# Masked attention over a history: whole-step transposes on VectorE, half of the score choice and the relu on ScalarE

### What is the reference?

```
# target (2048, 64), history (2048, 200, 64), mask (2048, 1, 200) of 0 and 1, the four weights 64 x 128 or 128 x 64
Q = target @ W_q;  K = history @ W_k;  V = history @ W_v        # per batch row b, position l
scores = einsum('ba,bla->bl', Q, K) / sqrt(128)
attention = relu(scores * mask)
out = einsum('bl,bla->ba', attention, V) @ W_o + target
```

### What was edited?

VectorE transposes both halves of load steps 0 to 2 in one instruction (`turn_step`); step 3 stays in halves. ScalarE no longer spreads the mask over the two candidates but converts it once. Of the scores, ScalarE multiplies the first candidate by a 0/1 column (`choose`), and VectorE adds the second one times its column, then multiplies by the mask. The relu moves into ScalarE's copies of the turned weights. The rest of 8 positions is spread over its four places by a 0/1 pattern ahead of the turn, so it is turned and placed with the others, and VectorE's `place_rest` goes. TensorE's order of work is the same; in ScalarE's order `choose` follows both `read_sums` of the window before.

```diff
...
@@ -51,11 +51,12 @@
         outs = sb("outs", [P, B // 2])
         const = sb("const", [P, C_END])
         msk = sb("msk", [P, L], I32)
-        msk_own = sb("msk_own", [P, 2, L])
-        masked = sb("masked", [P, 2, L])
-        att = sb("att", [P, MAIN + SQ])
-        w_main = sb("w_main", [P, JS, TILES, 2, GROUPS, 8])
-        w_rest = sb("w_rest", [P, TILES, 2, GROUPS, 8])
+        msk_f = sb("msk_f", [P, L])
+        chosen = sb("chosen", [P, L])
+        scores = sb("scores", [P, L])
+        att, att_rest = sb("att", [P, L]), sb("att_rest", [P, SQ])
+
+        w_all = sb("w_all", [P, JS + 1, TILES, 2, GROUPS, 8])
         sums = sb("sums", [P, SU // SQ, 2, SQ])
         csum_t = sb("csum_t", [2 * SQ, P])
         w_s = sb("w_s", [A, 4, D])
...
@@ -165,18 +168,23 @@
 
             def place_mask(w):
                 act.wait_ge(msk_loaded, (w + 1) * 16)
-                ge(act, masked_done, w)
-                for i in range(2):
-                    last = nc.scalar.activation(msk_own[:, i, :], msk[:], ACT.Copy, scale=const[:, C_SEL + i:C_SEL + i + 1])
-                last.then_inc(msk_placed, 1)
+                ge(act, att_ready, w)
+                nc.scalar.copy(msk_f[:], msk[:]).then_inc(msk_placed, 1)
+
+            def choose(w):
+
+                act.wait_ge(scored, (w + 1) * STEPS)
+                ge(act, scores_done, w)
+                nc.scalar.activation(chosen[:], ps_score[:, 0:L], ACT.Copy, scale=const[:, C_SEL:C_SEL + 1]).then_inc(chosen_done, 1)
 
             def place_weights(w):
+
                 act.wait_ge(at_done, w + 1)
                 for g in range(GROUPS):
                     rows = slice(g * SQ, (g + 1) * SQ)
-                    last = nc.scalar.copy(w_main[rows, :, :, :, g].rearrange("p j t u r -> p (j t u) r"),
-                                          ps_at[rows, 0:JS * D].rearrange("p (n r) -> p n r", r=8))
-                last.then_inc(main_placed, 1)
+                    last = nc.scalar.activation(w_all[rows, :, :, :, g].rearrange("p j t u r -> p (j t u) r"),
+                                                ps_at[rows, 0:(JS + 1) * D].rearrange("p (n r) -> p n r", r=8), ACT.Relu)
+                last.then_inc(w_placed, 1)
 
             def read_sums(w, u):
                 act.wait_ge(ctx_done, 2 * w + u + 1)
@@ -198,6 +206,7 @@
                 if not isinstance(w, int) or w >= 1:
                     read_sums(w - 1, 0)
                     read_sums(w - 1, 1)
+                choose(w)
                 place_weights(w)
 
             act.wait_ge(zeroed, 3)
...
@@ -244,25 +253,30 @@
                                     hist[:, s, 2 * half:2 * half + 2].rearrange("p t r l -> p (t r) l")[:, :, 0:MAIN]
                                     ).then_inc(turned_done, 1)
 
+            def turn_step(w, p, s):
+                for half in range(HALVES):
+                    dve.wait_ge(loaded[s][half], (w + 1) * 16)
+                ge(dve, ctx_done, 2 * (w - 2) + s // 2 + 1)
+                nc.vector.transpose(turned[:, p * STEPS + s].rearrange("p n j c -> p n (j c)"),
+                                    hist[:, s].rearrange("p t r l -> p (t r) l")[:, :, 0:MAIN]).then_inc(turned_done, HALVES)
+
             def turn_rest(w, p, s):
                 nc.vector.transpose(turned_rest[:, p * STEPS + s], hist[:, s, :, :, MAIN:L]).then_inc(rest_done, 1)
 
             def attend(w):
-                dve.wait_ge(scored, (w + 1) * STEPS)
+                dve.wait_ge(chosen_done, w + 1)
+                nc.vector.scalar_tensor_tensor(scores[:], ps_score[:, L:2 * L], const[:, C_SEL + 1:C_SEL + 2], chosen[:],
+                                               ALU.mult, ALU.add).then_inc(scores_done, 1)
                 dve.wait_ge(msk_placed, w + 1)
-                nc.vector.tensor_tensor(masked[:].rearrange("p i l -> p (i l)"), ps_score[:, 0:2 * L],
-                                        msk_own[:].rearrange("p i l -> p (i l)"), ALU.mult).then_inc(masked_done, 1)
-                dve.wait_ge(masked_done, w + 1)
-
-                nc.vector.tensor_tensor(att[:, 0:MAIN], masked[:, 0, 0:MAIN], masked[:, 1, 0:MAIN], ALU.max)
-                a, b = (masked[:, i, MAIN:L].rearrange("p (o l) -> p o l", o=1).broadcast_to([P, PAIRS, REST]) for i in range(2))
-                nc.vector.tensor_tensor(att[:, MAIN:MAIN + SQ].rearrange("p (o l) -> p o l", l=REST), a, b, ALU.max).then_inc(att_ready, 1)
-
-            def place_rest(w):
-                dve.wait_ge(at_done, w + 1)
-                src = ps_at_rest[:, 0:D].rearrange("p (n o r) -> p n o r", o=1, r=8).broadcast_to([P, 2 * TILES, GROUPS, 8])
-                own = const[:, C_K:C_K + SQ].rearrange("p (o g r) -> p o g r", o=1, r=8).broadcast_to([P, 2 * TILES, GROUPS, 8])
-                nc.vector.tensor_tensor(w_rest[:].rearrange("p t u g r -> p (t u) g r"), src, own, ALU.mult).then_inc(rest_placed, 1)
+
+                ge(dve, at_done, w)
+                dve.wait_ge(scores_done, w + 1)
+                nc.vector.tensor_tensor(att[:, 0:L], scores[:], msk_f[:], ALU.mult).then_inc(att_made, 1)
+                dve.wait_ge(att_made, w + 1)
+
+                rest = att[:, MAIN:L].rearrange("p (o l) -> p o l", o=1).broadcast_to([P, PAIRS, REST])
+                own = const[:, C_OWN:C_OWN + SQ].rearrange("p (o l) -> p o l", l=REST)
+                nc.vector.tensor_tensor(att_rest[:].rearrange("p (o l) -> p o l", l=REST), rest, own, ALU.mult).then_inc(att_ready, 1)
 
             def add_target(w):
                 dve.wait_ge(product_done, w + 1)
@@ -270,15 +284,15 @@
                 nc.vector.tensor_tensor(outs[:, at], ps_out[:, 0:HALF], tgt_t[:, at], ALU.add).then_inc(out_ready, 1)
 
             def window(w, p):
-                for s in range(STEPS):
-                    turn(w, p, s, 0)
-                    if s == STEPS - 1:
-                        attend(w)
-                    turn(w, p, s, 1)
+                for s in range(STEPS - 1):
+                    turn_step(w, p, s)
                     turn_rest(w, p, s)
                     if s == 1 and (not isinstance(w, int) or w >= 2):
                         add_target(w - 2)
-                place_rest(w)
+                turn(w, p, STEPS - 1, 0)
+                attend(w)
+                turn(w, p, STEPS - 1, 1)
+                turn_rest(w, p, STEPS - 1)
 
             dve.wait_ge(m_done, 1)
             nc.vector.tensor_scalar(m_score[:], ps_out[:, 0:D].rearrange("p (o d) -> p o d", o=1).broadcast_to([P, 2, D]),
@@ -303,7 +317,7 @@
                     pe.wait_ge(loaded[s][half], (w + 1) * 16)
                 if s == 0:
                     pe.wait_ge(g_placed, w + 1)
-                    ge(pe, masked_done, w)
+                    ge(pe, scores_done, w)
                 for q in range(2):
                     for t in range(TILES):
                         op = nc.tensor.matmul(ps_score[t * COLS:(t + 1) * COLS, 0:2 * L], g_cols[:, p, t, s, q, :],
...
@@ -330,24 +344,22 @@
             def sum_second(w, p, u):
                 sum_main(w, p, u, range(JS // 2, JS))
                 pe.wait_ge(rest_done, w * STEPS + 2 * u + 2)
-                pe.wait_ge(rest_placed, w + 1)
                 slots = slice(p * STEPS + 2 * u, p * STEPS + 2 * u + 2)
                 for t in range(TILES):
-                    op = nc.tensor.matmul(ps_c[u][t * COLS:(t + 1) * COLS, CU:SU], w_rest[:, t, u].rearrange("p g r -> p (g r)"),
+                    op = nc.tensor.matmul(ps_c[u][t * COLS:(t + 1) * COLS, CU:SU], w_all[:, JS, t, u].rearrange("p g r -> p (g r)"),
                                           turned_rest[:, slots, t, :], start=True, stop=True, tile_position=(0, t * COLS))
                 op.then_inc(ctx_done, 1)
 
             def turn_weights(w):
                 pe.wait_ge(att_ready, w + 1)
 
-                ge(pe, main_placed, w)
-                ge(pe, rest_placed, w)
+                ge(pe, w_placed, w)
 
                 by_half = ident.rearrange("p (t h n) -> p t h n", t=TILES, h=2)
                 for j in range(JS + 1):
-                    ps = ps_at[:, j * D:(j + 1) * D] if j < JS else ps_at_rest[:, 0:D]
+                    block = att[:, j * SQ:(j + 1) * SQ] if j < JS else att_rest[:]
                     for g in range(GROUPS):
-                        op = nc.tensor.matmul(ps[g * SQ:(g + 1) * SQ, :], att[:, j * SQ:(j + 1) * SQ], by_half[:, :, g // 2, :],
+                        op = nc.tensor.matmul(ps_at[g * SQ:(g + 1) * SQ, j * D:(j + 1) * D], block, by_half[:, :, g // 2, :],
                                               start=True, stop=True, tile_position=(0, g * SQ))
                 op.then_inc(at_done, 1)
 
...
@@ -444,7 +456,7 @@
     p = np.arange(P)
     c[:, C_ID:C_ID + P] = np.eye(P)
     n = np.arange(SQ)
-    c[:, C_K:C_K + SQ] = (p[:, None] // SQ == n // 8) & (p[:, None] % SQ // REST == n % PAIRS)
+    c[:, C_OWN:C_OWN + SQ] = p[:, None] % PAIRS == n // REST
     c[p, C_SEL + p % 2] = 1
     return c
 
```

(20 more changed lines are left out.)

### What does the profiler show before the change?

The page is one execution under the profiler, slowest core; times in us unless marked ns, Lnnn a source line. Parts: engine busy times, 40 slices in busy tenths (PEclk is TensorE's granted clock), DMA queues, the critical chain, the costliest instruction groups (busy, mean ns, idle before and its releaser), DMA issues.

```text
span 283.0 us, 9922 instructions
## 1 busy us (share of the span) xinstructions
PE 238.9 (84%) x4120; PEld 138.6 (49%) x4120; DVE 249.7 (88%) x273; ACT 72.0 (25%) x186; POOL 3.6 (1%) x7
## 2 busy tenths in 40 slices
PE   2088879889798989989798989989798989988885
PEld 1023446455454546455454546455454546455464
DVE  0099999999999999999999999999999999999720
ACT  3040405041230505041130505041130505031040
POOL 5000000000000000000000000000000000000000
PEclk9999799999999999999999999999999999999999
DMA  6998999999999999999999999999999999999110
GB/s 238 413 405 318 422 414 417 413 418 411 414 416 414 419 417 418 414 417 415 419 419 415 418 413 419 415 419 417 416 418 415 418 416 420 411 416 416 72 70 6
DMA packets 21614, 107.98 MB, mean 382 GB/s; under 512 B 2528, under 2 KB 4960, under 8 KB 21600
## 3 DMA queue, kind: packets, MB, share of 16 engines
q1 hardware_dynamic: 21600, 107.77, 93.5%
HBM read 107.23 MB, written 0.52 MB: 381 GB/s over the span
## 4 chain that ended last, share of the span: by engine, by line
DMA 60%; DVE 16%; PE 13%; issue 6%; SPq 4%; DVEq 1%; ACT 0%
DMA hist<-history 56%; DVE turned L243 10%; PE ps_score L309 8%; SPq L102 3%; DMA tgt_t<-target_t 3%; DVE masked L253 3%; PE ps_c L319 2%; DVE turned_rest L248 2%; DVE att L259 1%; PE ps_turn L362 1%; PE ps_out L372 0%; DVE att L257 0%; SPq L106 0%; DVEq L291 0%; DVEq L92 0%
## 5 line engine op out<-in xcount | busy, mean ns | idle before, releaser
L243 DVE STREAM_TRANSPOSE turned<-hist 128x1536 f32<-128x1536 f32 x128 | 219.7, 1744 | 9.8 <-DMA tgt_t<-target_t 9.8
L309 PE MATMUL ps_score<-hist,g_cols 128*32 128x400 f32 x1024 | 102.1, 517 | 26.9 <-DMA hist<-history 23.1
L319 PE MATMUL ps_c<-turned,w_main 128*32 128x256 f32 x1536 | 96.8, 383 | 0.8 <-issue 0.8
L319 PEld LDWEIGHTS ps_c<-turned,w_main 128*32 128x32 f32 x1536 | 54.6, 111 | 38.3 <-issue 19.1
L309 PEld LDWEIGHTS ps_score<-hist,g_cols 128*32 128x32 f32 x1024 | 31.8, 111 | 67.2 <-issue 66.2
L185 ACT COPY sums<-ps_c 128x320 f32<-128x320 f32 x32 | 13.7, 427 | 170.6 <-PE ps_c L336 170.6
L177 ACT COPY w_main<-ps_at 32x384 f32<-32x384 f32 x64 | 30.1, 470 | 14.8 <-PE ps_at_rest L350 14.3
L362 PEld LDWEIGHTS ps_turn<-const,sums 128*64 128x64 f32 x256 | 16.1, 138 | 9.9 <-issue 9.1
L362 PE MATMUL ps_turn<-const,sums 128*64 128x16 f32 x256 | 17.7, 210 | 0.5 <-ACT sums L185 0.5
L248 DVE STREAM_TRANSPOSE turned_rest<-hist 128x128 f32<-128x128 f32 x64 | 17.2, 268 | 0.0
L253 DVE TENSOR_TENSOR masked<-ps_score,msk_own 128x400 f32<-128x400 f32 x16 | 9.2, 574 | 7.0 <-PE ps_score L309 7.0
(11 more groups left out here) (36 smaller groups left out, 50.6 us busy)
## 6 DMA issues: line engine op xcount, KB each, us to landing
hist<-history SPq DMA_DIRECT2D x128, 800.0 KB, 10.4
msk<-mask SPq DMA_DIRECT2D x16, 100.0 KB, 9.3
out<-outs SPq DMA_DIRECT2D x1, 480.0 KB, 2.6
tgt_t<-target_t SPq DMA_DIRECT2D x1, 448.0 KB, 8.9
w_s<-weights SPq DMA_DIRECT2D x1, 128.0 KB, 2.2
const<-consts SPq DMA_DIRECT2D x1, 81.0 KB, 6.1
tgt_t<-target_t SPq DMA_DIRECT2D x1, 64.0 KB, 3.0
out<-outs SPq DMA_DIRECT2D x1, 32.0 KB, 1.5
```

What stands on the lines that cost most here:

```text
L243: nc.vector.transpose(turned[:, p * STEPS + s, half * n:(half + 1) * n].rearrange("p n j c -> p n (j c)"), hist[:, s, 2 * half:2 * half + ...
L309: op = nc.tensor.matmul(ps_score[t * COLS:(t + 1) * COLS, 0:2 * L], g_cols[:, p, t, s, q, :], hist[:, s, t, 2 * q:2 * q + 2].rearrange("p ...
L319: nc.tensor.matmul(ps_c[u][t * COLS:(t + 1) * COLS, 0:CU], w_main[:, j, t, u].rearrange("p g r -> p (g r)"), turned[:, slots, t * PAIRS:(t ...
```

### How long did it take before?

| What | Before |
| --- | --- |
| median time (3 runs) | 284.43 us (284.12 to 284.8) |
| profiled execution: its time, its span | 284.83 us, 283.0 us |
| TensorE busy | 238.9 us (84%) |
| VectorE busy | 249.7 us (88%), of it 219.7 us the large transposes |
| ScalarE busy | 72.0 us (25%) |
| history loads | 128 of 800 KB, median 10.4 us from issue to landing |
| HBM read over the span | 381 GB/s |
| mean granted TensorE clock | 0.993 of full |

### What was expected?

Transfers of history set the pace before; the change adds a loop through ScalarE's pick. Some 10 us over about 14 windows, plus about 1 us at the ends, little given back by startup: 295 us, range 289.5 to 300.

### Did it help?

The edit cost 7.2% of the run time.

The changed kernel took 305.39 us (median of 4 runs, 304.63 to 306.64), against 284.62 us for the kernel before on the same chip (284.12 to 285.57): a ratio of 1.0716, 95% interval 1.0682 to 1.075. It is 20.8 us slower. The profiled execution spans 302.6 us, 19.6 us more than before.

What follows compares the result with a forecast made beforehand.

Steps and rivals of the forecast that it cites:

- The cause of the wait: Before the turned weights, TensorE waits some 2.2 us for ScalarE's pick, which follows the read of the last sums.
- VectorE's relief buys nothing: Fused transposes, one rest product fewer and a halved mask copy relieve VectorE and ScalarE; bytes stay, so next to nothing gained.
- The price of the wait in a window: Waiting for DMA, 1.48 us, absorbs part; the remaining 0.7 us is paid in about 14 windows, some 10 us.
- The clock: The prediction had no term for TensorE's clock after the new wait.

### Why was the prediction right in its direction and wrong in its size?

The forecast was 295 us (289.5 to 300); the time was 305.39 us, 20.8 us slower instead of about 10.5.

**The cause of the wait: right.** The prediction said that ScalarE would pick its half of the scores only after the last sums of the window before, and that TensorE would wait about 2.2 us ahead of turning the weights (`turn_weights`). The trace after shows 2.18 us in nearly every window. This place in the order is the cause of the whole loss: with the pick moved ahead of the read of those sums, and all else of the change kept, the kernel took 285.71 us against 285.1 for the kernel before (ratio 1.0021, interval 0.999 to 1.0052). With nothing but a pick in that place, and VectorE's wait for it, added to the kernel before, it took 303.06 us.

**VectorE's relief buys nothing: right.** VectorE's work fell from 249.7 to 241.5 us, but the bytes stayed the same. With the pick ahead of that read, windows take 15.96 us as before, at 416 GB/s and a DMA share of 1.02: the transfers set the pace again.

**The price of the wait in a window: too high.** The prediction let 1.48 us of earlier waiting for DMA absorb part of the 2.2 us and charged the rest, 0.7 us, in each of 14 windows. Where the clock stayed at 1.00, a window of the kernel after took 16.23 us against 15.96, only 0.27 more. With products that nobody reads given to TensorE during the wait, the clock stayed up in all windows, and they took 16.23 to 16.70 us, 0.46 us more than before in the mean. The dearer ones are those in which TensorE's loop of two windows starts anew: there the scores follow the turned weights 0.4 us later. The kernel with the pick ahead has this gap too, where the transfers still set the pace and it costs nothing. More than 1.48 us was absorbed: in one window (from 165.94 us after, from 155.50 us before) the scores of the first, third and last load step began 0.48, 0.28 and 1.30 us sooner after the work ahead of them, 2.06 us in all. The trace before marks 1.48 us of this as waiting for DMA; whether the rest was that too is not shown.

**The clock: left out, and it is the larger part.** This is the step that failed. The sum took TensorE's work at the durations of the kernel before, where the clock is 1.00 in the steady stretch. The new wait changes the clock. In every second window the granted clock falls to the lower level after the wait (0.50 from 148.5 to 151.5 us); the turned weights and the next scores then take 1.60 and 2.45 us instead of 0.99 and 1.46, and the window 17.84 us. The sums of the last window ran at the lower clock too, so the stretch after the last turned weights took 18.5 us instead of 14.5. With those products, and the chain through ScalarE still holding up the turned weights, the clock was 0.999, the time 292.72 us and the span 289.9 us. So of the 19.6 us between the spans of 302.6 and 283.0 us, 12.7 go with the clock, and 6.9 are the price of the wait itself. The forecast of about 10.5 us was too much for the wait, 6.9, and had nothing for the clock, 12.7.

The Trainium skill, "TensorE: Matmul & The Clock Gate", section "A second HAM failure mode: psum-queue depth-cycling", describes a related case in another kernel: short idle times between groups of matmuls, as it cycles through PSUM banks, come often enough that the clock swings between its two levels, and the swings cost throughput between the bursts. The trace here shows such a swing, with 0.50 of the clock after the 2.18 us wait in every second window; here the wait was for a handover between engines. The same skill, "Trainium Kernel Development and Optimization", section "Performance Expectations", calls matmul busy time a bad measure of how close a kernel is to its limit. That holds here: it rose from 238.9 to 249.5 us for the same 4,120 matmuls while the kernel became slower, and the time of the weight loads stayed (138.6 and 138.3 us).

What stays open: why equal waits of 2.18 us lower the clock in one window and not in the next was not tried. Nor is it shown what TensorE does in the 0.4 us where its loop starts anew.

### What carries over to other kernels?

When work moves to another engine, ask what stands ahead of it in that engine's order, and what that in turn waits for: a copy of 0.43 us cost 20.8 us because it stood behind a read whose input comes later than its own. Price a new TensorE wait twice, once as time on the chain at full clock and once for the clock afterwards; products that nobody reads, put into the wait, tell the two apart. Freeing an engine that is nearly full gains nothing while the transfers set the pace.

### What did the runs show of the hardware?

A wait of 2.18 us in each window of about 17 us was enough to bring the granted clock to the lower level after every second one (0.50 from 148.5 to 151.5 us); it fell once TensorE was at work again, as it was 1.00 from 146.0 to 148.1 us. In the kernel before TensorE also waits in each window, 1.09 and 0.39 us at two places, and the clock stays at 1.00 in the steady stretch. In the kernel with the pick ahead it waits about 1.0 to 1.1 us for DMA and 0.32 us for VectorE, and the clock stays at 1.00 there as well.

One transpose of 128 x 3072 took 3.34 us, and two of 128 x 1536 back to back took 3.39 to 3.44 us: fusing them saves 0.1 us at most.
